# Fields in two VectorE operations, one flag matmul, side work in two paced lists, and the sum of products on VectorE

## The diff under test

Each field is now made by two VectorE operations: a comparison of `place` with its mirror that gives one flag for every row, and the minimum. The window flag gets rows of its own (a second copy of the y offsets, whose mirror is a steep ramp made by ScalarE), so one flag matmul with a wider set of rows does what two did, and the shift by 7 is in its weights. The pieces of a scene are worked on at every second step only. Side work is held in two lists, each paced over a span of units (the first over 208 units, about 0.8 pieces per unit), and `back` of the second pair stays behind the units. GpSimd's sum of a unit's two products is done by VectorE, right behind the products.

```diff
-    side = [job for job in WOVEN for _ in range(STEPS[job[0]] - opened.get(job, 0))]
+    pieces = [[job for job in jobs for _ in range(STEPS[job[0]] - opened.get(job, 0))] for jobs in WOVEN]
+    totals = [len(jobs) for jobs in pieces]
...
+        for side, total, (first, last) in zip(pieces, totals, SPANS):
+            due = total * min(max(units - first, 0), last - first) / (last - first)
+            if side is pieces[1] and pieces[0]:
+                continue
+            if total - len(side) < due or side is pieces[0] and not moved:
+                moved = piece(side) or moved
         assert moved
-    for job in dict.fromkeys(side):
+    for job in dict.fromkeys(pieces[0] + pieces[1] + [("back", 1)]):
...
-WOVEN = [("scene", 0, 0, 0), ("off", 0, 0), ("scene", 0, 0, 1), ("pha", 0), ("off", 0, 1), ("scene", 0, 1, 0), ("scene", 0, 1, 1), ("amp", 1),
-         ("off", 1, 0), ("scene", 1, 0, 0), ("scene", 1, 0, 1), ("pha", 1), ("off", 1, 1), ("scene", 1, 1, 0),
-         ("scene", 1, 1, 1),
-         ("pre", 0), ("back", 0), ("pre", 1), ("back", 1)]
...
+WOVEN = [[("scene", 0, 0, 0), ("off", 0, 0), ("scene", 0, 0, 1), ("pha", 0), ("off", 0, 1), ("scene", 0, 1, 0), ("scene", 0, 1, 1), ("amp", 1),
+         ("off", 1, 0), ("scene", 1, 0, 0), ("scene", 1, 0, 1), ("pha", 1), ("off", 1, 1), ("scene", 1, 1, 0),
+         ("scene", 1, 1, 1)],
+         [("pre", 0), ("back", 0), ("pre", 1)]]
+SPANS = [(-8, 200), (201, len(UNITS) - 4)]
...
-            def unit(s):
-                for _ in range(2):
-                    evacuated(pool, fill())
-                wait(pool, folded, s // QUAD - 1)
-                wait(pool, summed, s)
-                nc.gpsimd.tensor_tensor(live(s, sums[:, s // QUAD % 2, s % QUAD, :]),
-                                        live(s, weight_y[:, s // 2 % 2, 0, s % 2, :]),
-                                        live(s, weight_y[:, s // 2 % 2, 1, s % 2, :]), ALU.add).then_inc(summed, 1)
...
-                            nc.tensor.matmul(bank[:, 0:size], flag_sel[row, 0, :], flags_s[row, i % 2, 0, 0:size],
-                                             start=False, stop=False)
-                            nc.tensor.matmul(bank[:, 0:size], flag_sel[row, 1, :], flags_s[row, i % 2, 1, 0:size],
+                            nc.tensor.matmul(bank[:, 0:size], flag_sel[row, :], flags_s[row, i % 2, 0:size],
                                              start=False, stop=True).then_inc(ring_full[n % RING], 1)
...
-                                             ACT.Relu, bias=limit[rows, 0:1], scale=-1.0).then_inc(mirror_ready, 1)
+                                             ACT.Relu, bias=limit[rows, 0:1], scale=limit[rows, 2:3]).then_inc(mirror_ready, 1)
...
-            def side_flag(m, place, flags, rows):
-
-                v.tensor_scalar(flags[:, 0], place, limit[rows, 1:2], 0.5, ALU.is_ge, ALU.subtract)
+            def fold_field(m, place, flags, rows):
+
+                other = mirror[rows, m % 2, 0:columns(m)[1]]
                 dve.wait_ge(mirror_ready, m + 1)
-                link(v.tensor_tensor(place, place, mirror[rows, m % 2, 0:columns(m)[1]], ALU.min))
-
-            def window_flag(place, flags, rows):
-
-                link(v.tensor_scalar(flags[:, 1], place, limit[rows, 2:3], None, ALU.is_ge))
-                v.scalar_tensor_tensor(place, flags[:, 1], -7.0, place, ALU.mult, ALU.add).then_inc(field_ready, 1)
+                v.scalar_tensor_tensor(flags, place, limit[rows, 1:2], other, ALU.subtract, ALU.is_ge)
+                v.tensor_tensor(place, place, other, ALU.min).then_inc(field_ready, 1)
...
-                        if part < PARTS:
+                        if not odd and part < PARTS:
                             m = PARTS * i + part
                             lo, size = columns(m)
-                            place = place_a[rows, b * IPX + lo:b * IPX + lo + size]
-                            flags = flags_s[rows, m % 2, :, 0:size]
                             dve.wait_ge(place_ready, (th * NB + br) * OFILLS + part + 1)
-                            if odd:
-                                window_flag(place, flags, rows)
-                            else:
-                                side_flag(m, place, flags, rows)
+                            fold_field(m, place_a[rows, b * IPX + lo:b * IPX + lo + size],
+                                       flags_s[rows, m % 2, 0:size], rows)
...
+                filled = []
                 for j in range(2):
 
                     dve.wait_ge(relu_ready, 2 * (s // 2) + j + 1)
                     n = fill()
+                    filled.append(n)
                     bank = full(dve, n)
                     rows = live(s, weight_y[:, s // 2 % 2, j, s % 2, :])
                     v.scalar_tensor_tensor(rows, rows, 1.0, live(s, bank), ALU.min, ALU.mult)\
                         .then_inc(ring_free[n % RING], 1)
+                for n in filled:
+                    evacuated(dve, n)
+                wait(dve, folded, s // QUAD - 1)
+                v.tensor_tensor(live(s, sums[:, s // QUAD % 2, s % QUAD, :]),
+                                live(s, weight_y[:, s // 2 % 2, 0, s % 2, :]),
+                                live(s, weight_y[:, s // 2 % 2, 1, s % 2, :]), ALU.add).then_inc(summed, 1)
...
-                flag_sel[:, n, 0, to] = sides[side % 2]
-                flag_sel[:, TAPS + n, 0, to] = sides[side // 2]
-                flag_sel[:, TAPS + n, 1, to] = 32.0 if second else -32.0
-                flag_sel[:, OFF, 0, to] = -128.0 if second else -64.0
+                flag_sel[:, n, to] = sides[side % 2]
+                flag_sel[:, TAPS + n, to] = sides[side // 2]
+                flag_sel[:, WINDOWS + n, to] = 32.0 if second else -32.0
+                flag_sel[:, ONE, to] = (-64.0 if second else -32.0) - (sides[side % 2] + sides[side // 2]) / 2
         row_sel[:, TAPS + n, ROWS_Q + n] = 1.0
+        flag_sel[:, WINDOWS + n, ROWS_Q + n] = -7.0
```

More of the change, by code:

```diff
@@ L37 @@
 OFF = 2 * TAPS
-PT = OFF + C
-PTP = 64
+WINDOWS = OFF
+ONE = WINDOWS + TAPS
+POINTS = 32
+PTP = POINTS + C
 CUTS = (0, 8, 15, 22, KW)
@@ L140, in ready, with piece @@
         return True
-    def piece():
+    def piece(side):
         if not side:
@@ L169, in steps_in_order @@
             units += 1
-        moved = piece() or moved
+        for side, total, (first, last) in zip(pieces, totals, SPANS):
[4 more added lines that the diff above has]
+                moved = piece(side) or moved
         assert moved
-    for job in dict.fromkeys(side):
+    for job in dict.fromkeys(pieces[0] + pieces[1] + [("back", 1)]):
         for step in range(opened.get(job, 0), STEPS[job[0]]):
@@ L281, in build @@
         row_sel = sb("row_sel", [128, 128])
-        flag_sel_p = sb("flag_sel_p", [128, 128])
-        flag_sel = flag_sel_p[:, :].bitcast(BF16).rearrange("p (f m) -> p f m", f=2)
+        flag_sel_p = sb("flag_sel_p", [128, 64])
+        flag_sel = flag_sel_p[:, :].bitcast(BF16)
         x_diff = sb("x_diff", [PH, PB, 2, ROWS_X])
@@ L291, in build @@
         gn_rows = sb("gn_rows", [128, 2 * C])
-        fields = sb("fields", [128, 2 * ROW + PB * IPX + 6 * NMAX])
+        fields = sb("fields", [128, 2 * ROW + PB * IPX + 5 * NMAX])
         polar = fields[0:PH, 0:2 * ROW]
@@ L297, in build @@
         rest = fields[:, 2 * ROW + PB * IPX:]
-        flags_s = rest[:, 0:2 * NMAX].bitcast(BF16).rearrange("p (m f n) -> p m f n", m=2, f=2)
-        mirror = rest[:, 2 * NMAX:4 * NMAX].rearrange("p (m n) -> p m n", m=2)
-        rows_s = rest[:, 4 * NMAX:].rearrange("p (m n) -> p m n", m=2)
+        flags_s = rest[:, 0:NMAX].bitcast(BF16).rearrange("p (m n) -> p m n", m=2)
+        mirror = rest[:, NMAX:3 * NMAX].rearrange("p (m n) -> p m n", m=2)
+        rows_s = rest[:, 3 * NMAX:].rearrange("p (m n) -> p m n", m=2)
         spread = sb("spread", [128, LOADED, 2, 2 * NMAX])
@@ L525, in _ @@
                     pool.wait_ge(sel_ready, PB * b + i + 1)
-            def stage(name, th=0, br=0, b=0):
-                yield
-            def unit(s):
-                for _ in range(2):
-                    evacuated(pool, fill())
-                wait(pool, folded, s // QUAD - 1)
-                wait(pool, summed, s)
-                nc.gpsimd.tensor_tensor(live(s, sums[:, s // QUAD % 2, s % QUAD, :]),
-                                        live(s, weight_y[:, s // 2 % 2, 0, s % 2, :]),
-                                        live(s, weight_y[:, s // 2 % 2, 1, s % 2, :]), ALU.add).then_inc(summed, 1)
-            program(stage, unit=unit)
         @block.sync
@@ L1057, in stage @@
                             for c2 in range(2):
-                                part = slice(c2 * PTP, c2 * PTP + OFF)
+                                part = slice(c2 * PTP, c2 * PTP + POINTS)
                                 w0 = O_COLS[i] + 4 * c2
                                 k = min(w0 + 4, O_COLS[i + 1]) - w0
```

(33 more changed lines are left out.)

## The program it belongs to

```python
def deform_conv(x, wp, bp, wc):
    offset = conv2d(x, wp, 1) + bp[None, :, None, None]
    ...
    p = p0[None] + p_n[None, :, None, None] + offset
    qf = floor(p)
    qltx = clip(qf[..., :N], 0, Hp - 1);     qlty = clip(qf[..., N:], 0, Wp - 1)
    qrbx = clip(qf[..., :N] + 1, 0, Hp - 1); qrby = clip(qf[..., N:] + 1, 0, Wp - 1)
    px = clip(p[..., :N], 0, Hp - 1);        py = clip(p[..., N:], 0, Wp - 1)
    ...
    xo = g_lt * gather(qltx, qlty) + g_rb * gather(qrbx, qrby) + g_lb * gather(qltx, qrby) + g_rt * gather(qrbx, qlty)
    return conv2d(xo, wc, 1, stride=3)

amp3 = deform_conv(abs(rfft2(x)), wp_a, bp_a, wc_a)
pha3 = deform_conv(angle(rfft2(x)), wp_p, bp_p, wc_p)
```

## The kernel as it stood

| | |
|---|---|
| Time, median of 3 runs | 1226.44 us |
| The profiled execution's own time | 1226.03 us |
| Its span, slowest core | 1224.3 us (the eight cores: 1218.3 to 1224.3) |
| Granted TensorE clock, mean by core | 0.971 to 0.975 |
| TensorE matmul busy | 1148.6 us, 94% |
| VectorE busy | 847.4 us, 69% |
| ScalarE busy | 728.1 us, 59% |
| GpSimd busy | 355.8 us, 29% |
| L535, GpSimd sum of products, 288 times | 350.5 us, 1217 ns each |
| L1564, VectorE product, 576 times | 314.5 us, 565 ns each |
| L1307, VectorE side flag, 32x392, 100 to 1130 us | 513 ns each |
| L1313, VectorE window flag, 32x392, 100 to 1130 us | 415 ns each |

### Profiler output for the unedited kernel

The page is one execution under the profiler, slowest core; times in us unless marked ns, Lnnn a source line. Parts: engine busy times, 40 slices in busy tenths (PEclk is TensorE's granted clock), DMA queues, the critical chain, the costliest instruction groups (busy, mean ns, idle before and its releaser), DMA issues.

```text
span 1224.3 us, 16326 instructions; the slowest of 8 cores (1218.3 to 1224.3 us)
## 1 busy us (share of the span) xinstructions
PE 1148.6 (94%) x5110; PEld 624.9 (51%) x5110; DVE 847.4 (69%) x1417; ACT 728.1 (59%) x1016; POOL 355.8 (29%) x303
## 2 busy tenths in 40 slices
PE   3697999999999999998999999999999999999997
PEld 1563545555544555444555544445556655455463
DVE  6655778854888954878985487878994668766352
ACT  2266646766666767654666766576755776666231
POOL 1000325532232332232543223234332323334200
PEclk9798989999999999998999998999999999999998
DMA  5505444532544442544553244476552356544021
GB/s 127 144 6 162 137 129 116 161 96 79 147 130 138 136 108 81 149 122 112 138 145 112 78 143 110 135 188 171 124 158 83 109 137 180 139 134 134 18 54 28
DMA packets 71260, 146.87 MB, mean 120 GB/s; under 512 B 17492, under 2 KB 36200, under 8 KB 71048
## 3 DMA queue, kind: packets, MB, share of 16 engines
q1 hardware_dynamic: 71176, 145.83, 44.0%
HBM read 129.70 MB, written 16.09 MB: 119 GB/s over the span
## 4 chain that ended last, share of the span: by engine, by line
PE 83%; DVE 9%; issue 3%; ACT 2%; DMA 2%; SPq 0%; DVEq 0%; POOLq 0%; ACTq 0%
PE ring L944 30%; PE ring L947 28%; PE ps_acc L916 4%; PE ring L784 4%; PE ring L901 2%; PE ring L818 2%; PE ring L929 2%; DVE early L1564 2%; PE ring L744 1%; PE ring L723 1%; DVE fields L1314 1%; PE ring L850 1%; DMA spread<-rows_d 1%; PE ring L756 1%; PE ring L773 1%
## 5 line engine op out<-in xcount | busy, mean ns | idle before, releaser
L535 POOL TENSOR_TENSOR early<-early 128x392 f32<-128x392 f32 (+3 forms) x288 | 350.5, 1217 | 796.2 <-DVE early L1564 780.0
L944 PE MATMUL ring<-early,tab 128*128 128x392 f32 (+3 forms) x1152 | 501.7, 518 | 12.1 <-DVE early L1551 12.1
L947 PE MATMUL ring<-early,tab 128*128 128x392 f32 (+3 forms) x1152 | 485.7, 504 | 0.0
L1564 DVE SCALAR_TENSOR_TENSOR early<-early,ring 128x392 f32<-128x392 f32 (+3 forms) x576 | 314.5, 565 | 234.4 <-PE ring L947 219.4
L947 PEld LDWEIGHTS ring<-early,tab 128*128 128x128 f32 x1152 | 221.9, 193 | 171.2 <-issue 41.8
L944 PEld LDWEIGHTS ring<-early,tab 128*128 128x128 f32 x1152 | 208.1, 192 | 181.0 <-issue 88.4
L1177 ACT ACTIVATE early<-spread,y_bias 128x784 f32<-128x784 f32 (+1 forms) x288 | 264.2, 965 | 33.9 <-POOL early L535 28.8
L1169 ACT ACTIVATE early<-spread,y_bias 128x784 f32<-128x784 f32 (+1 forms) x144 | 139.9, 972 | 84.2 <-PE ring L947 68.7
L1170 ACT ACTIVATE early<-early,ones 128x784 f32<-128x784 f32 (+1 forms) x144 | 140.4, 975 | 4.7
L1551 DVE TENSOR_SCALAR early<-early 128x784 f32<-128x784 f32 (+1 forms) x144 | 137.3, 953 | 5.0
L1549 DVE TENSOR_SCALAR early<-spread,y_bias 128x784 f32<-128x784 f32 (+1 forms) x144 | 97.2, 675 | 5.0 <-DVE tab L1492 1.7
(11 more groups left out here) (169 smaller groups left out, 773.8 us busy)
## 6 DMA issues: line engine op xcount, KB each, us to landing
spread<-rows_d SPq DMA_DIRECT2D x192, 392.0 KB, 4.4
spread<-rows_d SPq DMA_DIRECT2D x64, 448.0 KB, 4.9
spread<-rows_d SPq DMA_DIRECT2D x48, 196.0 KB, 4.1
rows_d<-fields SPq DMA_DIRECT2D x96, 55.1 KB
spread<-rows_d SPq DMA_DIRECT2D x16, 224.0 KB, 3.6
rows_d<-fields SPq DMA_DIRECT2D x32, 63.0 KB
point_d<-u SPq DMA_DIRECT2D x4, 406.0 KB, 3.5
u<-point_d SPq DMA_DIRECT2D x4, 406.0 KB
```

The lines of the kernel that those rows point to most:

```text
L535: nc.gpsimd.tensor_tensor(live(s, sums[:, s // QUAD % 2, s % QUAD, :]), live(s, weight_y[:, s // 2 % 2, 0, s % 2, :]), live(s, weight_y[:, ...
L944: nc.tensor.matmul(live(s, bank), tab[:, scene, 0, j * 128:(j + 1) * 128], live(s, clamp_x[:, s // 2 % 2, 0, s % 2, :]), start=True, stop= ...
L947: nc.tensor.matmul(live(s, bank), tab[:, scene, 1, j * 128:(j + 1) * 128], live(s, clamp_x[:, s // 2 % 2, 1, s % 2, :]), start=False, stop ...
L1564: v.scalar_tensor_tensor(rows, rows, 1.0, live(s, bank), ALU.min, ALU.mult)\
```

## Timing with the edit

Change in run time: -3.0%.

The kernel now takes 1192.66 us (median of 4 runs, 1191.74 to 1194.53) against 1226.44 us. The ratio is 0.970 with a 95% interval of 0.964 to 0.976. By the medians that is 34 us faster, by the ratio 37, as it counts the run of 1238.36 us of the kernel before.

What follows compares the result with a forecast made beforehand. From about 105 us to the tail TensorE was taken to bound the kernel. From 1226 us, 7 for its own work, 9 for waits and 4 for clock and spread side work were taken off: 1206 us, range 1180 to 1234.

Steps and rivals of the forecast that it cites:

- the side that was given a chance of 0.60: The whole kernel gets faster by over 1%; within 1% had 0.27, slower by over 1% had 0.13.
- waits, clock and pacing: TensorE's waits for fields give 9 us; its clock and side work spread over the units give 4 us more.
- TensorE's own work: The second flag matmul goes; 32 hold TensorE at most 11.5 us, of which 7 us is counted as gain.
- The wait for the fields: At row matmul L818, cheaper field operations on VectorE win 9 of the 19.8 us that TensorE waited.
- the clock and the pacing together: A gain of 4 us for TensorE's clock and for side work spread over the units.
- The pacing: Side work spread over the units, counted within the 4 us that also covers the clock.
- The sums on VectorE: 288 sums add about 158 us to VectorE, fields return some 55; at about 910 us it stays under TensorE's 1149.
- The third: Some 40 us of VectorE's time may come back without GpSimd, since L1551's 910 ns mean hides instances near 0.57 us.
- The way to the other side: In stretches like 500:600, sums add some 15 us to VectorE's 81.2; unless pacing levels that, its queue gives about 1245 us.

## Afterwards

### Why the prediction was right on the direction and the range, and where it went wrong

**Main cause.** The kernel got faster because VectorE's last operation on a field (a field tells the units where each tap lies) now stands one step earlier in the fixed order of units and side pieces, with two units instead of one between it and the matmul on TensorE that needs it. With only this move, no operation removed, the kernel before went from 1226.1 to 1190.6 us, 36 us, as much as the whole change brought. The other parts nearly cancel: the lost flag matmul gives about 5 us, the pacing of the side work 5, and the sums of products on VectorE cost 12.

**The predicted time.** 1206 us, a gain of 20, was forecast; 1192.66 us was measured, a gain of 34. That lies inside the range of 1180 to 1234, and on the side that was given a chance of 0.60. That the total came near is in part luck: waits, clock and pacing were put at 13 us and the place alone brought 36, while the sums, which were put at no cost, took 12 back.

**TensorE's own work.** 7 us were counted for the flag matmul that goes. With the new fields alone and a second flag matmul of zero weights put back, the kernel took 1188.9 us instead of 1183.7, 5 us more, with 10.6 us in that matmul's records. This step held.

**The wait for the fields.** This step failed. The forecast was that the cheap minimum "ends the chain" in place of the dear last operation, so that 9 of the 19.8 us in which TensorE waited for the fields would be won by two operations fewer. It took the operations' durations for the cause and did not look at which step they stand in. With all four old operations a step earlier, nothing else changed, the waits went from 20.0 us to nothing. With the two new operations a step later, where the last of the old ones had stood, 13.1 us of waits were there again and the kernel took 1206.1 us, 22 us more than with them early. The waits were worth more than their own length as well. Behind one wait of 3.50 us in the kernel before, the granted clock was 0.54 for 7.5 us. With only the move of the four, the same 5110 matmul records took 1133.8 us, not 1148.6. In the stretch from 100 to 200 us of that kernel the granted clock is 0.95 and not 0.91, and from 500 to 600 us it is 1.00 and not 0.95, so the higher of TensorE's two levels (2.4 GHz) is held throughout. Ahead of the change, TensorE's gaps from 500 to 600 us came to 7.9 us. The forecast had 4 us for the clock and the pacing together; the busy time of TensorE alone gave back 14.8.

**The pacing.** Side work spread over the units was part of those 4 us, and gives 5 us alone (1220.0 against 1225.3 us). Its size held.

**The sums on VectorE.** Two terms were near: 158 us of sums forecast and 165.6 measured; some 55 us back from the fields, and 54 measured (92.2 us for four operations, 38.4 for two). The third was too small: 40 us were to come back without GpSimd beside VectorE. With the sums moved alone it was 109 us: 58 on the two clamps, which cut the positions to steps ahead of a unit's matmuls (from 234.5 to 176.2 us), 29 on the four old field operations (from 92.2 to 63.4 us), and the rest on other side work. VectorE was forecast at 910 us and stands at 875. What failed besides is the conclusion that a VectorE below TensorE's busy time costs nothing: moved alone, the sums cost 12 us. In the traces VectorE's operations follow the program's order, and the sum stands between a unit's products and all that comes behind them. TensorE's wait for the fields rose from 20.0 to 23.7 us and that for the second clamp from 12.1 to 16.9. In the changed kernel TensorE still waits 18.3 us for the second clamp, against 12.0 us with the new fields alone and GpSimd's sums.

**The way to the other side.** It was that VectorE, at 81.2 us of work from 500 to 600 us, could not take the sums, so that the kernel would take 1245 us. A part of this mechanism is there, an in-order queue that makes TensorE wait, and it is worth the 12 us of the sums moved alone (1237.1 us). It was hidden by the larger gain.

**What the two engines share.** In the kernel before, the second clamp took 953 ns on average, and 585 ns once GpSimd had no sums; the product that reads PSUM took 565 and 566 ns either way. The Trainium skill says in "SBUF — State Buffer", section "SBUF: two separate sides", that VectorE and GpSimd have one pair of SBUF ports in common, that whoever starts first holds it for the whole instruction, and that on VectorE's side it concerns operations with two SBUF inputs or in a two-port mode. The traces agree: the old last field operation has two SBUF inputs, the clamp takes 784 columns in about the time of a two-input add of 392 (570 against 568 ns), and both were slowed. One such field operation, which takes 0.56 us alone, began 0.35 us after a sum on GpSimd and ended about 0.4 us after that sum did. The Trainium skill's "GPSIMD Engine Reference", section "Engine selection", advises VectorE for an elementwise add, with GpSimd about twice as slow for two inputs. The price agrees, 575 against 1217 ns on average (997 at the shortest), but here the move cost 12 us, as TensorE waits for VectorE far more than it did for GpSimd's sums (one wait of 1.8 us).

**What stays open.** The new fields with the pacing and with GpSimd's sums weren't run together. From the ratios of the parts an estimate would be 0.9659 x 0.9959 x 1226.4 = 1180 us. It may be too low, as the pacing alone worked at least in part by a shorter wait for the fields (20.0 to 14.5 us), and with the new fields alone that wait is gone.

### What to carry to other kernels

When several engines follow one fixed order, ask of every handover in which step the producer's last operation stands, not only how long it takes: close ahead of the consumer it drags what stands before it in its engine's queue into the wait, and a step earlier it can be free. Test it by moving the operation, with its price unchanged, before making it cheaper. And when one change has several parts, run each alone: here one of three parts gave more than all three together (42 against 34 us), and one cost 12 us.

### What the runs showed that was not expected

An operation's mean duration depended on its place. The same last field operation, mostly 32x392 f32 with bf16 flags, took 1247 ns behind the products, where GpSimd was at its sum, and 573 ns a step earlier, with GpSimd as busy as before (354.2 against 355.8 us); the new minimum took 719 ns early and 1346 late. And a GpSimd whose result nobody reads cost 51 us beside a VectorE with 875 us of work. In the kernel before, the second clamp was the slow one (953 ns); here the second took 585 ns and the first 1031, against 638 without GpSimd's adds.
